# Expert stage: the output splits of an expert ahead of the weight-chunk split of the same step, on ScalarE and VectorE

**Trace summary.** The page is one execution under the profiler, slowest core; times in us unless marked ns, Lnnn a source line. Parts: engine busy times, 40 slices in busy tenths (PEclk is TensorE's granted clock), DMA queues, the critical chain, the costliest instruction groups (busy, mean ns, idle before and its releaser), DMA issues.

```text
span 856.3 us, 12867 instructions; the slowest of 8 cores (845.4 to 856.3 us)
## 1 busy us (share of the span) xinstructions
PE 793.5 (93%) x5332; PEld 492.5 (58%) x5332; DVE 654.6 (76%) x692; ACT 451.9 (53%) x625; POOL 243.0 (28%) x94
## 2 busy tenths in 40 slices
PE   4999999988999999678978889999999999999997
PEld 3544444433444444245656655545688778888886
DVE  5877777779999999997579997988776646654662
ACT  3111111156456775214569944648486857675772
POOL 0000000009999999951027700002320000000000
PEclk9999999999999999888999999999999999999999
DMA  5633333326376431322670000001275476346500
GB/s 170 163 99 100 104 109 108 108 63 135 108 223 155 121 119 50 98 49 82 153 192 2 2 2 1 1 1 50 74 226 162 135 241 208 133 153 246 221 26 13
DMA packets 17626, 94.32 MB, mean 110 GB/s; under 512 B 2336, under 2 KB 2848, under 8 KB 7712
## 3 DMA queue, kind: packets, MB, share of 16 engines
q1 hardware_dynamic: 17568, 93.50, 36.3%
HBM read 89.04 MB, written 0.26 MB: 104 GB/s over the span
## 4 chain that ended last, share of the span: by engine, by line
PE 55%; DVE 23%; DMA 8%; ACT 8%; issue 3%; SPq 3%; DVEq 0%; ACTq 0%
PE psum L1394 17%; PE psum L1396 17%; PE psum L1395 17%; DMA raw<-in_first_stream 7%; DVE wlo L856 4%; DVE S L990 3%; DVE A L984 3%; SPq L454 2%; ACT whi L525 2%; DVE A L856 2%; DVE S L1329 2%; ACT A L525 2%; ACT A L649 1%; DVE A L1090 1%; DVE S L979 1%
## 5 line engine op out<-in xcount | busy, mean ns | idle before, releaser
L490 POOL TENSOR_TENSOR run_sum<-run_sum,S 128x512 f32<-128x512 f32 x64 | 171.5, 2680 | 196.6 <-ACT S L565 190.7
L525 ACT ACTIVATE whi<-raw 128x2048 f16<-128x2048 f32 x52 | 99.2, 1908 | 218.6 <-PE psum L1396 184.1
L856 DVE SCALAR_TENSOR_TENSOR wlo<-raw,whi 128x2048 f16<-128x2048 f32 x51 | 127.6, 2502 | 44.8 <-ACT whi L525 44.8
L1394 PE MATMUL psum<-whi,A 128*128 128x512 f16 x288 | 111.8, 388 | 14.8 <-DVE A L984 12.1
L1395 PE MATMUL psum<-wlo,A 128*128 128x512 f16 x288 | 112.1, 389 | 0.0
L1396 PE MATMUL psum<-whi,A 128*128 128x512 f16 x288 | 111.6, 388 | 0.0
L1394 PE MATMUL psum<-A,whi 128*128 128x512 f16 (+1 forms) x272 | 100.6, 370 | 3.6 <-DVE wlo L895 3.6
L1395 PE MATMUL psum<-A,whi 128*128 128x512 f16 (+1 forms) x272 | 100.6, 370 | 0.0
L1396 PE MATMUL psum<-A,wlo 128*128 128x512 f16 (+1 forms) x272 | 100.6, 370 | 0.0
L1394 PE MATMUL psum<-S,whi 128*128 128x256 f16 (+1 forms) x304 | 85.3, 281 | 2.3 <-DVE S L886 2.3
L1396 PE MATMUL psum<-S,wlo 128*128 128x256 f16 (+1 forms) x304 | 85.4, 281 | 0.0
(11 more groups left out here) (193 smaller groups left out, 1564.5 us busy)
## 6 DMA issues: line engine op xcount, KB each, us to landing
raw<-in_ctx_stream SPq DMA_DIRECT2D x32, 1024.0 KB, 6.0
raw<-in_first_stream SPq DMA_DIRECT2D x16, 1024.0 KB, 10.3
A<-in_first_stream SPq DMA_DIRECT2D x16, 1024.0 KB, 15.3
S<-in_second_stream SPq DMA_DIRECT2D x8, 1024.0 KB, 6.6
raw<-in_square_stream SPq DMA_DIRECT2D x5, 1024.0 KB, 6.0
S<-in_slot_embeds SPq DMA_DIRECT2D x4, 1024.0 KB, 9.6
S<-A SPq DMA_DIRECT2D x32, 128.0 KB, 2.3
A<-in_x SPq DMA_DIRECT2D x4, 256.0 KB, 5.4
```

The costliest lines, as they stand in the source:

```text
L490: nc.gpsimd.tensor_tensor(run_sum[:, :], run_sum[:, :], S[:, tile, :], ALU.add).then_inc(sum_kept, 1)
L525: nc.scalar.activation(flat(w[u][0]), raw[u], ACT.Copy, scale=1.0 if n == N_WQ else UP).then_inc(split_hi, 1)
L856: nc.vector.scalar_tensor_tensor(flat(w[u][1]), raw[u], UP, flat(w[u][0]), ALU.mult, ALU.subtract).then_inc(split_lo, 1)
L1394: nc.tensor.matmul(out_, lhs[0], rhs[0], start=start, stop=False)
```

**Starting point.**

| what | value |
|---|---|
| time before, median of 3 runs | 860.83 us (858.52 to 861.33) |
| span of the profiled execution, slowest core (core 4) | 856.3 us |
| spans of all cores | 845.4 to 856.3 us |
| mean granted TensorE clock of core 4 | 0.986 |
| busy over the whole span: PE / DVE / ACT | 93% / 76% / 53% |
| total wait of PE at L1789 for L1350, 640 to 850 us, cores 4, 0, 3, 6 | 6.9, 6.9, 6.4, 6.3 us |

**Computes.**

```python
    def _L0_ffn_ref(x, norm_gamma, slot_norm_gamma, slot_embeds, w1, b1, w2, b2):
...
        slots = jnp.einsum('bnd,bnes->besd', xn, dispatch)
        h = jnp.einsum('besd,edh->besh', slots, w1) + b1[None, :, None, :]
        h = jax.nn.gelu(h, approximate=False)
        eo = jnp.einsum('besh,ehd->besd', h, w2) + b2[None, :, None, :]
        eo = eo.reshape(b, e * s, DIM)
        out = jnp.einsum('bmd,bnm->bnd', eo, combine)
        return out
    x = x + _L0_xattn_ref(_layernorm(x, axis=-1), ctx_1024, ctx_1024, _lenS2, _lenS2, L0_xattn_W, L0_xattn_b)
    x = x + _L0_attn_ref(_layernorm(x, axis=-1), L0_attn_W_attn, L0_attn_W_proj)
    x = x + _L0_ffn_ref(_layernorm(x, axis=-1), L0_ffn_norm_gamma, L0_ffn_slot_norm_gamma, L0_ffn_slot_embeds, L0_ffn_w1, L0_ffn_b1, L0_ffn_w2, L0_ffn_b2)
    return x
```

**Change tried.** At hc 1 ScalarE executes `out_high` directly after the hidden values and before the split of chunk i+3. VectorE executes `keep_out` (hc 0) and `out_low` (hc 1) directly after the hidden values and before its split of chunk i+3. No instruction is added or taken away, and TensorE's program and the loads stay as they are.

```diff
@@ -832,10 +832,10 @@
                 hidden(i)
                 if i == 0:
                     act.wait_ge(slot_lo, MC)
+                if hc == 1 and e:
+                    out_high(e - 1)
                 if i + 3 < E * HC:
                     hi_part(N_EXP + i + 3)
-                if hc == 1 and e:
-                    out_high(e - 1)
                 if hc == HC - 1 and e + 1 < E:
                     second_high(e + 1)
             out_high(E - 1)
@@ -1362,15 +1362,15 @@
             for i in range(E * HC):
                 e, hc = divmod(i, HC)
                 hidden_low(i)
+                if hc == 0 and e:
+                    keep_out(e - 1)
+                if hc == 1 and e:
+                    out_low(e - 1)
                 if i + 3 < E * HC:
                     lo_part(N_EXP + i + 3)
                 if i == 0:
                     dve.wait_ge(rec_mm, 1)
                     nc.vector.tensor_copy(rec_rows[:, :], psum[:, 5, :]).then_inc(rec_copied, 1)
-                if hc == 0 and e:
-                    keep_out(e - 1)
-                if hc == 1 and e:
-                    out_low(e - 1)
                 if hc == HC - 1 and e + 1 < E:
                     second_low(e + 1)
             keep_out(E - 1)
```

**Forecast.** The prediction took the expert stage as bound by TensorE; 6.9 us of pauses plus a few tenths at the high-part matmuls made about 7.2 us saved, giving 853.6 us, range 850.5 to 856.8.

**After the run.** New time over old: 0.9907, so faster.

| | before | after |
|---|---|---|
| time, median | 860.83 us | 850.73 us (850.22 to 851.32, 5 runs) |
| ratio to before | | 0.9907, 95% interval 0.9893 to 0.9920 |
| span of the profiled execution, slowest core | 856.3 us | 849.0 us |
| expert stage, start of the first to start of the last gelu (L800), core 4 | 219.7 us (626.4 to 846.1) | 211.2 us (625.5 to 836.7) |
| the same, shortest and longest of the 8 cores | 211.1 and 219.9 us | 211.1 and 211.2 us |

The kernel became faster; the ratio times the median of before is 852.8 us.

The account below looks back on a forecast made before the run.

Parts of the forecast that it names:

- Where the pause is, and that it goes: Expert stage, low-part matmuls of the combine: the wait for the output's low split, 6.9 us over six, vanishes for experts 1 to 6.
- Nothing given back: ScalarE's chunk split, pushed back by one short output split, and the output write-out moved ahead at hc 0 cost nothing.
- The fear of lateness spreading: Later steps: late chunks make ScalarE delay hidden values six times, half a microsecond net each, about 864 us; chance of slower 0.02.
- 7.2 us forecast: Expert stage, total gain: 6.9 us plus a few tenths at the high-part matmuls, about 7.2 us.
- larger term: Low-part matmuls of the combine: TensorE's pauses for the output's low split go, 6.9 us over six occurrences.
- The other term: High-part matmuls of the combine: a further gain of a few tenths of a microsecond.

**Why the prediction was right, and where its sum was short.**

**The main cause.** TensorE's low-part matmuls of `combine`, which add an expert's output into the result, waited for VectorE's low split of that output. That split stood, in VectorE's program order, behind the split of a weight chunk for whose load ScalarE stood idle 3 to 4 us. With the change the expert stage of the profiled core fell from 219.7 to 211.2 us, and all eight cores now take 211.1 or 211.2 us. Two independent edits of the kernel before confirm it: with VectorE's order alone changed, the stage took 211.1 to 212.3 us and no pause of the low-part matmuls was left; with both old orders kept and only the chunk's load issued ahead of the second matrix's load, it took 211.1 to 211.2 us, too. With ScalarE's order alone changed the pauses stayed (7.2 us on the slowest core) and the ratio to before was 1.0001. So it takes both, a late load and VectorE's output split queued behind it, to make the loss; taking the late load away ended it, and moving VectorE's split alone ended all but 0.9 of the 8.5 us.

**Where the pause is, and that it goes: right.** The forecast was that the output split would have some 6 us of slack once it no longer stood behind the load. With the change the low split ended 5.2 us ahead of its use, and no core lists a wait there.

**Nothing given back: right.** The forecast was that the chunk split, now one short output split later in ScalarE's program, would lose nothing, because it waits for its load anyway. It still does (19.7 us in the stage of core 4 after, up to 3.7 us each). The stage with the change is as long, to 0.1 us, as with the loads swapped and the old orders kept; what moved ahead of the chunk splits, VectorE's write-out of the output at hc 0 included, thus costs nothing measurable. No run moved that write-out alone, so that it is no part of the gain is argued and not shown: TensorE waits for it once in the stage, 0.6 us, before and after alike.

**The fear of lateness spreading: did not happen.** The slower case in the prediction was that a shorter period would let chunks come late at the later steps too, which would hold up the hidden values and TensorE. Loads stayed late on six of eight cores and the stage stayed at 211.1 us; taking the lateness away on top of the change gave the stage nothing more.

**The size: 7.2 us forecast; 8.5 us in the stage of the profiled core, 8.0 us by the ratio (0.0093 of 860.83 us; 6.9 to 9.2 by its interval).** The ratio's interval holds the forecast; it is the stage that shows the sum to be short. Its larger term, 6.9 us for six pauses, came from the list of waits, where idle time is counted from the modelled end of the matmul before. TensorE in the kernel before, core 4:

```profile
695.00 0.27 PE L1396 MATMUL psum<-S 128*128 128x256 f16 x1
695.22 1.04 PE L1785 MATMUL psum<-S 128*128 128x512 f16 x4
697.61 0.60 PE L1789 MATMUL psum<-S 128*128 128x512 f16 x2 [1.35 <-DVE S L1350]
```

Counted from start to start, the low-part matmuls came 2.39 us behind the high-part ones before (695.22 to 697.61) and 0.87 us after (692.29 to 693.16), so this pause cost 1.52 us where the row says 1.35. Over all six the low-part matmuls lost 7.9 us, 1.0 us more than the list says. The other term, a few tenths at the high-part matmuls, was about right: these began 0.50 and 0.22 us behind the matmul ahead of them at the first two experts and 0.11 us, as after, at the other four, 0.5 us in all. With 0.1 us behind the low-part matmuls that is the 8.5 us of the stage.

The kernel's time fell by less than the stage. The slowest core's span fell by 7.3 us (856.3 to 849.0), since after the change other cores were the slowest, 1 and 3, which entered the stage at 627.6 us, 1.2 us later than core 4 had before.

**What the reasoning left out.** The prediction spoke as if each core lost the same. Three of the eight cores of the kernel before, in its profile, had no pause (stages of 211.1 to 211.2 us), as ScalarE waited at most 1.4 us for a load there. The gain still counts because the metric takes the slowest core. In the 17 undisturbed executions of the kernel before, each pair of neighbouring cores had a core of at least 852.8 us, while the faster core of the pair took at most 848.4 us. In the profile the cores with the pauses spanned 852.3 to 856.3 us and those without 845.4 to 848.0 us, so it seems that some core with the pauses is always there.

**How much lateness the old order could bear.** The traces of before give it for each pause. For core 4, expert by expert (the loss is the time from the last matmul ahead of `combine` to the first behind it, start to start, less the same time after the change, 1.40 or 1.41 us):

| expert | 1 | 2 | 3 | 4 | 5 | 6 |
|---|---|---|---|---|---|---|
| ScalarE's wait for the chunk load, us | 4.10 | 3.82 | 3.25 | 3.56 | 3.37 | 3.45 |
| TensorE's loss at `combine`, us | 1.93 | 1.64 | 1.07 | 1.39 | 1.20 | 1.28 |

The loss is the wait less 2.2 us each time, and so it is on the other four late cores. Core 1 of the same kernel also has a wait below 2.2 us. Its timeline gives the load wait of ScalarE at the fifth and sixth `combine`, and then TensorE's low-part matmuls there:

```profile
777.05 1.91 ACT L525 ACTIVATE whi<-raw 128x2048 f16<-128x2048 f32 x1 [3.74 <-DMA raw<-in_first_stream]
...
804.38 1.91 ACT L525 ACTIVATE whi<-raw 128x2048 f16<-128x2048 f32 x1 [1.79 <-DMA raw<-in_first_stream]
```

```profile
781.67 0.60 PE L1789 MATMUL psum<-S 128*128 128x512 f16 x2 [1.35 <-DVE S L1350]
...
809.40 0.59 PE L1789 MATMUL psum<-S 128*128 128x512 f16 x2
```

A wait of 3.74 us cost 1.57 us, again 2.2 us less, and one of 1.79 us cost none. The old order had 2.2 us of slack, and the late loads used it up.

The engines' strict order is what makes the queue matter. The Trainium skill, page "PSUM — Partial Sum Buffer", section "Engine vs sequencer instructions", says that the queues of ScalarE and VectorE are strict first in, first out. The traces agree: in the run with only ScalarE's order changed, the high part was ready at 690.0 us, and VectorE, idle for 4.14 us for the chunk that stood first in its program, began the output's low split only at 697.33.

**What to carry to other kernels.**

Where an engine that works in order holds a short job that the critical engine will soon want, and a long job for later that waits for a transfer, put the short one first; then the transfer may be late without harm. Before valuing such a pause, look at all cores and at start-to-start distances of the matmuls: here the idle column gave 6.9 us for what cost 7.9. And follow the chain one step further back: here the load stood, in the sync queue, behind an unrelated load that waited for its buffer, and swapping the two ended the lateness on every core and was worth as much in the stage (211.1 or 211.2 us). That order alone does not make a load late, as three cores of the kernel before had it and waited at most 1.4 us.

**What the runs showed of the hardware.**

Two neighbouring cores did not get the same load time. Landing of the `raw` chunks from issue, before, 700 to 770 us, first core 2 (6 loads), then core 3 (4 loads):

```profile
DMA to landing us min/median/max: 6.9/8.2/9.6
```

```profile
DMA to landing us min/median/max: 9.6/11.7/15.2
```

Over 640 to 845 us, 12 loads on each core, the medians were 8.2, 8.4 and 8.8 us on the three cores without pauses and 10.6 to 11.9 us on the five with them. The rates of cores 2 and 3, 640 to 845 us of each core's own time in 40 slices (GB/s), show the bursts; core 2 first:

```profile
GB/s 217 5 66 387 270 301 6 0 320 339 304 64 3 145 425 321 134 3 22 372 411 222 0 3 225 430 361 11 3 51 428 416 131 0 3 2 3 0 0 0
```

```profile
GB/s 352 42 0 285 269 326 147 3 67 297 283 371 11 0 153 297 320 254 5 2 265 299 422 40 3 59 315 401 253 0 3 184 355 424 64 3 0 2 3 0
```

In most bursts core 2 begins earlier. It reaches 411 to 430 GB/s in its last four. In the slices in which both move at least 220 GB/s, core 3 gets 265 to 326 and core 2 222 to 411. In four of its bursts core 3 has its peak, 371 to 424, only near the end, in a slice in which core 2 moves 64 or less. The Trainium skill, page "HBM Reference", section "Specifications (TRN2)", says that the two cores of a domain share its bandwidth, about 358 GB/s each when both stream and about 425 for one alone. The 430, in a slice in which core 3 moved 59, agrees with the latter figure. In shared slices the two were not equal: 265 GB/s on core 3 stood beside 411 on core 2. That sharing decides which core is late is a reading of these rows and not shown: no run kept one core's loads away from the other's, and in the kernel before cores 0 and 1 were both late (21.2 us of waits each). With the change both cores of a pair can be late (cores 4 and 5: 19.7 and 25.8 us of waits) at no cost.
